# Low parts of the masked feed-forward rows: from POOL to DVE

## The diff under test

In batches 1 to 3 the low parts of the four slices are made on DVE by a new function `a_low`, each placed ahead of or behind a pair of maxima, and POOL's two calls of `hidden_low` in its loop over these batches are gone. Batch 0 keeps its low parts on POOL. `low_part` is an older function of DVE: it waits for the high part and subtracts.

```diff
             for b in range(1, B):
-                hidden_low(b, 0)
                 rotate_k(b - 1)
                 bias(b)
-                hidden_low(b, 2)
                 if b == 1:
                     pool.wait_ge(S["cleared"], 16 * FILLS)
                 scatter(b - 1)
...
+            def a_low(b, i):
+
+                low_part(h_lo[:, i % 2, :], hm[i % 2], h_hi[:, i % 2, :], "h_lo", "h_hi", b * 4 + (i + 1))
+
...
             b_normed(0)
             a_masked(1, 0)
             low_part(t1_lo, bank[6][:], t1_hi, "t1_lo", "t1_hi", 1)
+            a_low(1, 0)
             a_score_maxima(1, 0)
             a_masked(1, 1)
...
                 a_score_maxima(b, 2)
+                a_low(b, 1)
                 a_score_maxima(b, 3)
                 b_rotate(b - 1)
                 b_logits(b - 1)
                 a_masked(b, 2)
                 b_rotate_sum(b - 1)
                 a_score_maxima(b, 4)
+                a_low(b, 2)
                 a_masked(b, 3)
                 a_score_maxima(b, 5)
+                a_low(b, 3)
                 a_score_maxima(b, 6)
                 a_score_maxima(b, 7)
...
                     a_masked(b + 1, 0)
                     low_part(t1_lo, bank[6][:], t1_hi, "t1_lo", "t1_hi", b + 1)
                     b_gated_norm(b - 1)
+                    a_low(b + 1, 0)
                     a_score_maxima(b + 1, 0)
                     a_masked(b + 1, 1)
```

## The computation

```python
xn = layernorm(x)
x = x + attention(xn) + block_ffn(xn)     # 16 heads, 2 key/value heads, softmax
xn = layernorm(x)
x = x + lightning_attention(xn) + moe(xn) # 16 heads; 8 experts, the best 2 of each token

def block_ffn(x):                          # x: 1024 x 256
    prob = softmax(x @ Wr.T + br)
    mask = 1 on the 4 largest of 16 blocks of each token, else 0
    h = gelu(x @ W1.T)                     # 1024 x 1024, 16 blocks of 64
    h = h * mask[:, :, None]
    return h @ W2.T
```

## Baseline

| what | value |
|---|---|
| time, median of 3 runs | 399.91 us (398.95 to 403.92) |
| profiled execution | 400.91 us |
| its span in the trace | 399.1 us |
| PE busy | 328.3 us (82%) |
| DVE busy | 252.8 us (63%), 694 instructions |
| ACT busy | 148.6 us (37%) |
| POOL busy | 121.1 us (30%), 157 instructions |
| mean granted clock of PE | 0.941 |

### Profiler output for the unedited kernel

The page is one execution under the profiler, slowest core; times in us unless marked ns, Lnnn a source line. Parts: engine busy times, 40 slices in busy tenths (PEclk is TensorE's granted clock), DMA queues, the critical chain, the costliest instruction groups (busy, mean ns, idle before and its releaser), DMA issues. The chain is left out here.

```text
span 399.1 us, 6430 instructions
## 1 busy us (share of the span) xinstructions
PE 328.3 (82%) x2204; PEld 232.8 (58%) x2204; DVE 252.8 (63%) x694; ACT 148.6 (37%) x274; POOL 121.1 (30%) x157
## 2 busy tenths in 40 slices
PE   1855888788989989989989978988898699989920
PEld 0834664478773678874678762467655365656510
DVE  5687656358989778989777981668715343462307
ACT  2621327426357424546424536413043123333300
POOL 3574152015603013704003713002207422333320
PEclk9995799989999999999999998999699989999985
DMA  8980039499874300066300065080316811211026
GB/s 236 379 240 16 0 104 293 108 287 261 324 118 83 88 4 2 2 110 104 87 5 2 0 95 118 2 316 28 92 40 105 156 52 52 77 52 55 27 73 242
DMA packets 35199, 44.23 MB, mean 111 GB/s; under 512 B 4573, under 2 KB 31663, under 8 KB 35040
## 3 DMA queue, kind: packets, MB, share of 16 engines
q1 hardware_dynamic: 31280, 36.16, 34.3%
q0 software_dynamic: 3200, 7.53, 7.1%
q10 hardware_dynamic: 688, 0.13, 0.3%
HBM read 19.19 MB, written 15.64 MB: 87 GB/s over the span
## 5 line engine op out<-in xcount | busy, mean ns | idle before, releaser
L454 POOL TENSOR_TENSOR h_lo<-arena,h_hi 128x512 fp32r<-128x512 f32 x16 | 21.4, 1342 | 110.2 <-ACT h_hi L1061 110.2
L1424 DVE TENSOR_REDUCE nm<-bank 128x2 f32<-128x512 f32 x64 | 40.5, 679 | 11.4 <-PE bank L642 11.3
L226 PE MATMUL bank<-t_hi,w_hi 128*128 128x256 f32 x120 | 39.4, 328 | 7.5 <-DVE t_lo L1354 3.0
L428 POOL DMA_INDIRECT ys_scratch<-q_hat,back x23 | 23.0, 998 | 64.5 <-ACT q_hat L1061 59.6
L1606 DVE TENSOR_TENSOR q_hat<-bank,q_hat 128x256 f32<-128x256 f32 x23 | 9.7, 423 | 45.7 <-ACT q_hat L1199 45.7
L226 PE MATMUL bank<-t_lo,w_hi 128*128 128x256 f32 x120 | 35.0, 291 | 0.0
L226 PE MATMUL bank<-t_hi,w_lo 128*128 128x256 f32 x120 | 34.8, 290 | 0.0
L1633 DVE TENSOR_TENSOR arena<-bank,c_decay 128x512 f32<-128x512 f32 x32 | 21.7, 689 | 18.3 <-PE bank L809 18.3
L226 PE MATMUL bank<-w_hi,h_hi 128*128 128x256 f32 x96 | 30.6, 319 | 1.3 <-DVE h_lo L1354 1.3
L226 PEld LDWEIGHTS bank<-t_hi,w_hi 128*128 128x128 f32 x120 | 24.4, 204 | 10.1 <-ACT ex L1075 3.6
L226 PE MATMUL bank<-w_lo,h_hi 128*128 128x256 f32 x96 | 28.5, 297 | 0.0
(11 more groups left out here) (232 smaller groups left out, 812.4 us busy)
## 6 DMA issues: line engine op xcount, KB each, us to landing
xs_scratch<-q_hat SPq DMA_DIRECT2D x9, 1028.0 KB, 13.6
ex<-in_experts SPq DMA_DIRECT2D x8, 768.0 KB, 10.4
q_hat<-qk_sp SPq DMA_DIRECT2D x42, 128.0 KB, 3.9
arena<-xs_scratch SPq DMA_DIRECT2D x23, 128.5 KB, 2.1
k_hat<-qk_sp SPq DMA_DIRECT2D x18, 128.0 KB
ex<-in_w SPq DMA_DIRECT2D x2, 1024.0 KB, 7.5
arena<-ys_scratch SPq DMA_DIRECT2D x4, 512.0 KB, 5.1
c_decay<-in_c_decay POOLq DMA_DIRECT2D x1, 1024.0 KB, 6.7
```

The costliest lines, as they stand in the source:

```text
L226: ins = pe.matmul(dst, lhs[a], rhs[b], start=first and i == 0, stop=last and i == 2, skip_group_check=True)
L428: pool.indirect_dma_start(ys_dram, bass.IndirectOffsetOnAxis(ap=back[:, k:k + 1], axis=0), y_sb[k % 2], None, bounds_check=2 * NTOK - 1, o ...
L454: pool.tensor_tensor(out=h_lo[:, i % 2, :], in0=hm[i % 2], in1=h_hi[:, i % 2, :].bitcast(F32), op=ALU.subtract).then_inc(S["h_lo"], 1)
L1424: dve.tensor_reduce(nm[:, :, slot(h):slot(h) + 1], bank[3 * (h % 2)][:].rearrange("p (j t) -> p j t", j=NJ), AX.X, ALU.max).then_inc(S["ma ...
```

## A guess before measuring

VectorE (DVE) was taken to bound a batch, with TensorE waiting for its maxima. From about 399.5 us, 3 x (1.2 - 0.9) = 0.9 us slower gave a forecast of 400.3 us, range 397.0 to 403.0.

## On the chip

Slower: a run takes 1.7% more time than it did.

| what | kernel before | kernel after |
|---|---|---|
| time, median of 4 runs | 399.43 us (397.97 to 403.92) | 406.33 us (404.38 to 408.88) |
| ratio after to before | | 1.0169, 95% interval 1.0126 to 1.0211 |
| span of the profiled execution | 399.1 us | 402.6 us |
| mean granted clock of the four runs after | | 0.941, 0.926, 0.925, 0.942 |

The kernel became slower by about 1.7%. Measured once more in a later group of runs, it took 404.75 us against 401.09 us, ratio 1.0066 (1.0022 to 1.0110). The direction is the same; the size is not, and the two intervals do not meet.

A forecast was written before the change was run, and what follows sets the result against it.

The forecast's parts named there:

- What DVE pays: Twelve subtractions moved to DVE, each at an undisturbed multiply's 0.68 us: 8.2 us more work.
- The holes: Per batch, second and fourth subtractions hide in DVE's waits for TensorE; the first costs perhaps 0.3 us, the third 0.68.
- an allowance of this kind: Some disturbance of each batch's second subtraction by POOL's rotation, included in the cost of 1.2 us a batch.
- What DVE gets back: DVE's rotation, less disturbed by POOL: 0.4 us on its sum, 0.3 to 0.8 on multiplies, about 0.9 a batch.
- Who slowed the sum: In DVE's rotation, the sum took 1.09 to 1.51 us, the latter beside POOL's subtraction at 225.63.
- The sum: Over three batches, 1.2 us cost less 0.9 us won back in each: 0.9 us slower, from about 399.5 us.
- The relief of POOL: Taking twelve of sixteen subtractions, 1.3 to 1.6 us each, from POOL is itself worth nothing; POOL had time.

The follow-up runs named there:

- one with a part of it taken back: The kernel after, with the third of the four subtractions of each batch back on POOL behind its bias: 402.85 us, ratio 1.0148.
- the extra fills: The kernel after, with 23 instead of 16 filling products of TensorE ahead of the last batch's second layer: 403.23 us, ratio 1.0119.

## Looking back

### Why the prediction was wrong

The forecast was 400.3 us, 0.9 us slower, with a range of 397.0 to 403.0 us; the kernel took 406.33 us, 1.7% slower (1.3 to 2.1%), and 0.7% slower (0.2 to 1.1%) when it was measured again. The direction was right and the size was not.

**The main cause.** The added subtractions made VectorE's chain in the batches longer, by 2.0 and 2.2 us in two profiles (1.2 us in the first, whose first batch began with a wait for TensorE that was 0.7 us shorter), and a delay of that chain costs more than its own length. The run that shows it: the kernel before, with nothing but 1.8 us of idle maxima added to VectorE in batch 1, took 405.09 us against 401.09 us, ratio 1.014 (1.008 to 1.020), where the change took 404.75 us on the same chip. That the rest is TensorE's clock is argued, not shown: each kernel whose VectorE chain was lengthened spent 5 to 11 us more at half of the full clock than the kernel before beside it, and in four of five profiles of kernels with the change (one with a part of it taken back) the attention of the last batch had 6.8 or 10.2 us at half where the kernel before had 3.4, and took 24.1 to 25.5 us in place of 22.9 and 23.0.

Point by point:

- **What DVE pays.** One low part on DVE was put at 0.68 us, the price of an undisturbed multiply of the same shape: the median was 0.678 us. Right.
- **The holes.** The second was to fall into a hole of 0.86 us and the fourth into TensorE's products. In the last batch the hole shrank to 0.27 us and the fourth moved nothing: right. In batch 2 the second stood against POOL's rotation and took 1.47 us; an allowance of this kind was in the sum. That POOL's rotation, moved earlier, would meet the normalisation of the next batch there (1.69 us in place of 0.73) was not.
- **What DVE gets back.** POOL's rotation was to start two to three us sooner, and DVE's rotation beside it was to win 0.9 us a batch. In batches 2 and 3 POOL's did start sooner, and DVE's sum fell from 1.51 to 1.17 and 1.12 us; with its multiplies, the rotation won 1.5 and 0.7 us. In batch 1 it did not: POOL's rotation waited there for the activation of the keys in both kernels and began 2.13 us ahead of DVE's before and 1.95 us after, and DVE's sum now started 0.11 us behind POOL's bias and took 2.25 us, so that the rotation lost 0.6 us. That is 1.6 us won in place of 2.7; taking all three batches as alike was the first error. Batch 1 cost 0.9 to 1.9 us, not 0.3; batches 2 and 3 cost 0.36 and -0.06 us against 0.3 us forecast for each, in batch 2 partly by luck, as two unforeseen meetings with POOL were made up by a pair of multiplies that took 1.16 us in place of 2.37. It is the smaller error: the three together came to 1.2 to 2.2 us against 0.9 forecast.
- **Who slowed the sum.** The forecast laid the sum's 1.51 us to POOL's subtraction beside it. The lines of before show the bias ahead of that subtraction: it ends at 225.23, 0.48 us into the sum, and the sum ends 1.03 us later. The subtraction itself, 1.62 us in place of 1.29, was the one that waited. So where POOL's bias lies against DVE's sum decides, and in batch 1 the change moved the sum to the bias's start.

```profile
223.76 1.47 POOL L434 TENSOR_TENSOR x_all<-x_all,bo_b 128x512 f32<-128x512 f32 x1
...
224.75 1.51 DVE L1495 TENSOR_TENSOR arena<-arena 128x512 f32<-128x512 f32 x1
```

- **The sum.** This is the step that failed: "Sum: 3 x (1.2 - 0.9) = 0.9 us slower" lets a delay of DVE cost its own length and has no term for what a delay brings behind it, TensorE's clock first of all. (It also starts from 399.5 us, where the median on record was 399.91 us, and 399.5 + 0.9 is 400.4; both are too small to matter.) The page of the kernel before showed that clock at half or partly so in several slices. The bare delay is the measure of the step: 1.8 us of delay cost 4.0 us, and 3.6 us cost 5.6 us. With the term that the runs give (6.6 to 9.9 us more at half for the change, with and without the extra fills, at 0.25 us each: 1.6 to 2.5 us) and the batches' 1.2 to 2.2 us, 2.8 to 4.7 us follow. That covers the 3.7 us between the medians of the second measurement, which by its ratio's interval are 0.9 to 4.4 us; the first, at 6.9 us between medians of four runs each, lies above it, and two of its four runs had still lower clocks, 0.925 and 0.926.
- **The relief of POOL.** It was put at nothing apart from DVE's rotation. No run shows the relief alone. With the subtractions made on both engines the batches were 4.9 us longer, with those of DVE alone 1.2 to 2.2 us, so leaving POOL's out gave 2.7 to 3.7 us once DVE made its own; part of that is meetings of the two engines that neither the kernel before nor the change has (DVE's sum took 2.2 us in two of those batches).

**On the clock.** TensorE's granted clock has two levels in these traces, 1.00 and 0.50 of 2.4 GHz. The falls looked at stand behind stretches in which TensorE waited: for the transfer of the maxima in the last batch (1.2 to 2.1 us), for the statistics behind its projection (2.0 us, in the first profile after the change), and, with the bare delay, for the transfer in batch 1 (busy 7.11 of the 9.90 us ahead of the fall). The attention of the last batch took 22.06 us without a fall and 25.5 us with 10.2 us at half. In the Trainium skill, "TensorE: Matmul & The Clock Gate", section "Part 1: The HAM clock gate (the "warmup" mystery)", the array's clock is halved when the engine was idle and activity releases it. The falls behind waits agree with that; the 13.70 us at half clock in which TensorE was busy throughout do not, and there the measurement decides.

**What stays open.** Why a fall lasts 3.4 us in one kernel and 10.2 us in another, with nearly the same wait ahead of it (gaps of 1.27 and 1.31 us), is not settled. The fall of 13.7 us behind a wait of 2.0 us, the largest difference of the first profiled pair, did not come back: not with seven more filling products in that gap, and not without them when the change was profiled again; the loss stayed, 403.23 us against 397.61 us with the products and 404.75 us against 401.09 us without. Over the whole of that first pair the time at half clock was the same, 46.7 and 47.3 us, so there the clock accounts for single stretches and not for the difference. That a lower clock causes the longer stretches is read from their lengths; no run held the clock fixed. How much slower the change is, 0.7 or 1.7%, depends on the occasion.

### What to carry to other kernels

Do not price a delay on the chain that TensorE waits for at its own length alone: here 1.8 us of delay cost 4.0 us. Look at the granted clock of each run and of each stretch before explaining a difference of one per cent by instructions, and at a stretch that the change cannot touch: the part ahead of batch 1 differed by 2.26 us between two profiles of one chip. And moving work to a faster engine moves its meetings with the slower one as well: what counts is which instruction of the other engine it will start behind, batch by batch.

### What was not expected of the hardware

- With both inputs in SBUF, a DVE instruction that started just behind a POOL instruction took as long as what was left of that one plus about its own time: 2.25 us in place of 1.10 (start 0.11 us behind a POOL instruction of 1.28 us), 1.47 in place of 0.66.
- A stretch at half clock can go on while TensorE is busy throughout: 13.70 of 13.70 us from 269.9 in the kernel after, and it can go on while TensorE is nearly always busy, 9.74 of 10.20 us from 243.0 in that kernel with more fills.
